# Whole-row accumulating scatters, two in flight, with a per-tile table of waits, in the expert stage of an attention and mixture-of-experts kernel

## The chip, the cores and the metric

The kernel runs on 1 core of a Trainium2 chip. The metric is device microseconds (us) of one execution on that core. Its engines are named as in the profile: PE (TensorE, matmuls), PEld (its weight loads), DVE (VectorE), ACT (ScalarE), POOL (GpSimd) and SP (SyncE). An engine name with a q behind it (PEldq) is its sequencer.

## What is computed

The input is x of 32 x 128 x 512 floats, that is 4096 rows (tokens) of 512 numbers. A cross attention is added to it, and then a mixture of experts; the change concerns the second.

```
x = x + _L0_xcond_ref(_layernorm(x, axis=-1), ctx_2048, ctx_2048, itok_B_779_1933)
x = x + _L0_ffn_ref(_layernorm(x, axis=-1), ...)
...
shared = jax.nn.silu(x @ shared_gate_w) * (x @ shared_up_w) @ shared_down_w
logits = x @ router_w
top_val, top_idx = jax.lax.top_k(logits, K)            # K = 2 of E = 8 experts
probs = jnp.zeros_like(logits).at[...].set(jax.nn.sigmoid(top_val))
xin = probs.T[:, :, None] * x[None]
gu = jnp.einsum('etd,edf->etf', xin, gate_up_w)
h = jax.nn.silu(gate) * up
expert_out = jnp.einsum('eti,eid->etd', h, down_w)
combined = shared + expert_out.sum(axis=0)
```

Each row goes through the shared expert and through the two experts that its logits choose. For the inputs that the reference draws, the eight experts are chosen 1005, 1044, 994, 992, 1021, 1062, 1003 and 1071 times (a count worked out from the reference). In tiles of 128 rows that makes 8, 9, 8, 8, 8, 9, 8 and 9 tiles, together 67.

## The kernel before

The program has three stages, one after the other, with a barrier between them. Each stage is written as one instruction stream per engine, and counting semaphores order the streams against each other.

**attention** (up to about 775 us of the span) writes x after the attention to `x2_dram`.

**route** (to about 1011 us) norms each of the 32 blocks of 128 rows, adds the shared expert, writes the sum to `out`, and lists for each expert the rows that chose it. At its end DVE makes the plan: for each of TILES = 71 tiles its expert (`owner`), its 128 row numbers (`ids`) and its scales. 71 is the most that can be needed (64 full tiles and 7 for the remainders); the four tiles past the 67th have owner E and carry rows with scale 0. In the last tile of an expert the places that are left over are filled with row numbers of the tile ahead of it, also with scale 0. `plan_rows` computes per tile its owner and its place `nth` among the owner's tiles, `plan_values` and `spread_values` spread per-tile numbers from partitions into a row, and `plan_ids` turns the row numbers. The steps of the plan run one by one: the helper `then` waits after each.

**experts** (from about 1011 us to the end) is a pipeline over the 71 tiles. For tile t:

- POOL gathers the 128 rows by an indirect DMA (`gather`, L1571) into a ring of six x buffers;
- ACT norms them (`norm_x`, L1631), PE transposes (`turn`, L1688), ACT and DVE make a high and a low half-precision part (L1638, L1601);
- PE multiplies by the expert's gate and up weights (`gate_up`, L1702, 12 matmuls), ACT and DVE form the hidden tile (L1645, L1608), PE transposes it (L1713), ACT and DVE split it (L1652, L1613), PE multiplies by the down weights (`down`, L1727, 6 matmuls);
- ACT scales the result into one of three y buffers (`copy_y`, L1660);
- POOL adds it to `out` by indirect DMAs that accumulate (`add_y`, L1582).

PE reads the owner of a tile into a register (`value_load`, L1681), twice per tile. POOL has the order add 0, gather 5, add 1, gather 6 and so on, after five gathers. PE has the order gate_up(i), turn(i + 1), down(i - 1), turn_hidden(i). ACT has high_hidden(i - 1), copy_y(i - 2), silu(i), high_xt(i + 1), norm_x(i + 2), so that the copy of y of tile k stands behind the norm of tile k + 3.

A row can be in two tiles: in those of its two experts, and, as a filling, in the last and the last but one tile of one expert. Two additions to one row must not be in flight together. Before, each tile's addition is cut in two halves of 256 numbers per row: the left halves of all rows by one DMA, the right halves by another. Half h of tile i waits until half h of tile i - 1 has landed. The row numbers for halves are `half_ids`, two per row.

Of the kernel before, what the change touches and what calls it, by code (L numbers as in the profile page):

```python
# [38 lines left out]
P = 128  # L39
# [699 lines left out]
HALVES = 2  # L739
# [27 lines left out]
def route(nc, x2_dram, list_dram, down_w, out, keep):  # L767
# [5 lines left out]
    with ExitStack() as ctx:  # L773
# [51 lines left out]
        vals = sb("p_vals", [P, 4, 1], F32)  # L825
        diagonal = sb("p_diagonal", [P, 4, TILES], F32)
# [27 lines left out]
        vals_ps = turn_ps[:, 0:4 * TILES].rearrange("p (k i) -> p k i", k=4)  # L854
# [87 lines left out]
        def _(pool):  # L942
# [28 lines left out]
            def start_list():  # L971
# [29 lines left out]
                for t in range(2):  # L1001
# [5 lines left out]
                G.tensor_copy(entry[:, :, :, 0], iota_i[:, :].rearrange("p (t k) -> p t k", k=TOP))\  # L1007
                    .then_inc(consts, 1)
# [96 lines left out]
        def _(dve):  # L1105
# [55 lines left out]
            def choose(g):  # L1161
# [4 lines left out]
                if g == 0:  # L1166
                    dve.wait_ge(consts, 28)
# [57 lines left out]
            def plan_rows():  # L1225

                owner, first, line, nth, want, other = (row_f[:, k:k + 1] for k in range(6))
# [11 lines left out]
                then(V.scalar_tensor_tensor(other, line, -1.0, want, ALU.add, ALU.add))  # L1239
                then(V.tensor_copy(row_u[:, 0:1], line))  # L1240
                V.tensor_copy(row_u[:, 1:2], other).then_inc(rows_done, 1)

            def plan_values():
# [3 lines left out]
                then(V.tensor_scalar(vals[:, 0], owner, float(E - 1), None, ALU.min))  # L1247
                then(V.tensor_scalar(onehot[:, 0], num_e[:, 0], owner, None, ALU.is_equal))
# [4 lines left out]
                                keep["ident"][:, 0:TILES].rearrange("p (o i) -> p o i", o=1).broadcast_to([P, 4, TILES]),  # L1253
                                vals[:, :, :].broadcast_to([P, 4, TILES]), ALU.mult).then_inc(vals_done, 1)

            def spread_values():
# [4 lines left out]
                then(V.tensor_copy(keep["y_scale"][:, :], vals_ps[:, 3]))  # L1261

            def plan_ids():
# [9 lines left out]
                for h in range(HALVES):  # L1273
                    then(V.tensor_scalar(keep["half_ids"][:, h], listed_ps[:, 0], float(HALVES), float(h), ALU.mult,
                                         ALU.add))
# [125 lines left out]
        def _(pe):  # L1401
# [55 lines left out]
            def rank(g):  # L1457

                p = g % 2
                pe.wait_ge(consts, 28)  # L1460
# [11 lines left out]
            def down_sums():  # L1472
                pe.wait_ge(d_squared, D_CHUNKS)
                pe.wait_ge(consts, 28)
                nc.tensor.matmul(d_norm_ps, ones_32[:, :], d_sums[:, :], start=True, stop=True).then_inc(d_summed, 1)
# [10 lines left out]
            def spread():  # L1486
                pe.wait_ge(vals_done, 1)
                pe.wait_ge(xt_low, B)
                nc.tensor.matmul(turn_ps[:, 0:4 * TILES], ones_32[:, :], diagonal[:, :, :].rearrange("p k i -> p (k i)"),
# [36 lines left out]
def experts(nc, x2_dram, out, keep):  # L1526
# [4 lines left out]
    half_rows = out.rearrange("b p (h d) -> (b p h) d", h=HALVES)  # L1531
# [289 lines left out]
```

## Time and profile before

| what | us |
|---|---|
| median of 3 runs | 1400.55 (1398.55 to 1401.94) |
| the profiled execution | 1397.36 |
| its span in the profile | 1395.6 |
| PE busy in the span | 1207.8 |
| POOL busy in the span | 967.3 |
| expert stage, from the first gather to the end of the span | 384.1 |

The span is what the profiler saw of one execution; 1.8 us lie around it. The expert stage begins with the first gather at 1011.50 us. A clock of 1.00 in the rows below is TensorE's full one, 2.4 GHz.

### The profile page before, as it was taken

Reading aid. Unit: us, or ns where it says so; the run is one execution under the profiler, and the core shown is the slowest. Engines: PE = TensorE matmul, PEld = TensorE weight load, DVE = VectorE, ACT = ScalarE, POOL = GpSimd, SP = SyncE. Lnnn points to the kernel's source line nnn. Section 1 sums busy time; section 2 is a strip of 40 time slices with the busy share of each in tenths; the row PEclk is TensorE's granted clock in tenths of the full one; section 3 lists DMA queues with packets and bytes.
Section 4 is the critical chain, followed back from the end, with each engine's and each line's share of the span. In section 5 each row is a group of like instructions: output and inputs, shape, how many; then the busy total and the mean of one; then the engine's idle time right before and its main releaser. Section 6 shows DMA issues by size and latency. Waiting matters only on the chain. (4 is left out here: it accounts for less than half of the span.)

```text
span 1395.6 us, 27023 instructions
## 1 busy us (share of the span) xinstructions
PE 1207.8 (87%) x9153; PEld 492.8 (35%) x9153; DVE 896.6 (64%) x1401; ACT 902.2 (65%) x1360; POOL 967.3 (69%) x1184
## 2 busy tenths in 40 slices
PE   0797998999899999999996397999589999999994
PEld 0222222222222222322331354555245544444542
DVE  3996998899899989999991364666423333332331
ACT  0486897889799878888886254565145554444542
POOL 5545467865888889999921456666358888887885
PEclk9998999999999999999998588999889999999998
DMA  3378654545555555555543632331146666666664
GB/s 98 95 233 243 195 178 142 153 143 163 152 150 167 148 157 162 166 168 169 150 125 99 226 98 69 89 88 47 55 83 102 104 105 104 105 104 99 103 105 65
DMA packets 140635, 181.68 MB, mean 130 GB/s; under 512 B 32166, under 2 KB 84134, under 8 KB 140504
## 3 DMA queue, kind: packets, MB, share of 16 engines
q1 hardware_dynamic: 110632, 142.26, 34.3%
q0 software_dynamic: 29872, 37.71, 16.5%
q8 instruction: 79, 1.29, 0.4%
q14 instruction: 52, 0.43, 0.1%
HBM read 109.11 MB, written 70.24 MB: 129 GB/s over the span
## 5 line engine op out<-in xcount | busy, mean ns | idle before, releaser
L520 DVE TENSOR_REDUCE neg_max<-score_ps 128x2 f32<-128x1024 f32 x512 | 608.7, 1214 | 77.8 <-PE score_ps L660 72.2
L579 ACT ACTIVATE probs<-score_ps 128x1024 f32<-128x1024 f32 x512 | 520.9, 1025 | 109.3 <-PE score_ps L679 102.6
L698 PE MATMUL o_ps<-probs,v_t 128*32 128x256 f32 x4096 | 334.3, 398 | 17.0 <-ACT o_sb L586 15.3
L1582 POOL DMA_INDIRECT out_dram<-e_y,half_ids_all x142 | 223.3, 1572 | 62.5 <-issue 43.5
L660 PE MATMUL score_ps<-stack 48*128 48x512 f16 x1024 | 206.4, 400 | 53.8 <-DMA stack<-split_dram 33.1
L679 PE MATMUL score_ps<-stack 50*128 50x512 f16 x1024 | 203.9, 395 | 5.9 <-DMA stack<-nm_rows 4.3
L1702 PE MATMUL e_gu_ps<-gate_up,e_xt 128*128 x852 | 197.7, 382 | 4.6 <-issue 2.0
L1631 ACT ACTIVATE e_xn<-e_x,x_shift_all,x_scale_all 128x512 f32<-128x512 f32 x71 | 57.8, 813 | 153.6 <-DMA e_x<-x_dram,ids_all 153.2
L1613 DVE TENSOR_TENSOR e_hid_t<-e_ht_ps,e_hid_t 128x256 f16<-128x256 f32 x71 | 30.2, 425 | 176.6 <-ACT e_hid_t L1652 176.6
L698 PEld LDWEIGHTS o_ps<-probs,v_t 128*32 128x32 f32 x4096 | 83.1, 109 | 164.4 <-issue 156.3
L679 PEld LDWEIGHTS score_ps<-stack 50*128 50x128 f16 x1024 | 49.2, 93 | 206.0 <-issue 102.8
L1702 PEld LDWEIGHTS e_gu_ps<-gate_up,e_xt 128*128 128x128 f16 x852 | 83.4, 98 | 100.3 <-issue 22.9
L1727 PE MATMUL e_down_ps<-down,e_hid_t 128*128 x426 | 104.0, 380 | 7.3 <-ACT e_y L1660 6.0
L660 PEld LDWEIGHTS score_ps<-stack 48*128 48x128 f16 x1024 | 51.1, 94 | 148.0 <-ACT probs L579 74.6
L1571 POOL DMA_INDIRECT e_x<-x_dram,ids_all x71 | 71.2, 1003 | 35.3 <-issue 16.8
L1432 PE MATMUL r_gu_ps<-gate_up,r_xt 128*128 128x512 f16 x384 | 91.3, 389 | 0.0
L403 POOL TENSOR_SCALAR nm_scaled<-neg_max 128x16 f32<-128x16 f32 x64 | 16.4, 256 | 92.0 <-DVE neg_max L520 92.0
L1608 DVE SCALAR_TENSOR_TENSOR e_hid<-e_gu_ps,up_scale_all,e_gate 128x256 f32<-128x256 f32 x71 | 34.4, 484 | 68.1 <-ACT e_gate L1645 68.1
L1066 POOL DMA_INDIRECT list_dram<-p_entry,p_slot x64 | 62.9, 983 | 18.5 <-issue 17.5
L389 POOL TENSOR_SCALAR q_norm<-x_in,moments,q_scale 128x512 f32<-128x512 f32 x32 | 66.5, 2077 | 0.0
L416 POOL TENSOR_TENSOR num<-num,rden_rows 128x512 f32<-128x512 f32 x32 | 40.8, 1275 | 34.1 <-DMA rden_rows<-rden_dram 34.0
L1727 PEld LDWEIGHTS e_down_ps<-down,e_hid_t 128*128 128x128 f16 x426 | 41.3, 97 | 47.8 <-issue 17.2
(230 smaller groups left out, 1613.7 us busy)
## 6 DMA issues: line engine op xcount, KB each, us to landing
stack<-split_dram SPq DMA_DIRECT2D x384, 64.0 KB, 2.3
split_dram<-split_sb SPq DMA_DIRECT2D x64, 256.0 KB, 3.0
o_dram<-o_sb SPq DMA_DIRECT2D x128, 128.0 KB, 3.9
x_in<-in_x_dram SPq DMA_DIRECT2D x32, 256.0 KB, 4.0
ctx_sb<-in_ctx_dram SPq DMA_DIRECT2D x32, 256.0 KB, 4.1
gate_up<-in_L_ffn_gate_up_w_dram SPq DMA_DIRECT2D x8, 1024.0 KB, 6.5
num<-o_dram SPq DMA_DIRECT2D x32, 256.0 KB
x_again<-in_x_dram SPq DMA_DIRECT2D x32, 256.0 KB
```

Of the source, the lines that this page charges most:

```text
L389: nc.gpsimd.tensor_scalar(q_norm[:, :], x_in[:, p], moments[:, 0:1], q_scale[:, 1:2], ALU.subtract, ALU.mult).then_inc(q_normed, 1)
L520: nc.vector.tensor_reduce(neg_max[:, t % 2, pair // 2, :, column_of:column_of + 1], score_ps[:, (2 * n) % SCORE_RING], AX.X, ALU.max, nega ...
L579: nc.scalar.activation(probs[:, n % PROBS_RING], score_ps[:, slot], ACT.Exp, scale=1.0 / SCORE_SCALE)\
L660: last = nc.tensor.matmul(score_ps[:, (2 * n) % SCORE_RING, half], stack[rows, t % 2, 0, pair, g * P:(g + 1) * P], stack[rows, t % 2, 1, p ...
L679: last = nc.tensor.matmul(score_ps[:, (2 * (n + STEPS) + 1) % SCORE_RING, half], stack[rows, t % 2, 1, pair, g * P:(g + 1) * P], stack[row ...
L698: last = nc.tensor.matmul(o_ps[row:row + SLOT, cols], v_t[:, t % 2, g, 2 * pair + half, :], probs[:, n % PROBS_RING, half, q * L // 2:(q + ...
L1066: G.indirect_dma_start(out=entries, out_offset=bass.IndirectOffsetOnAxis(ap=slot[:, g, k, r:r + 1], axis=0), in_=entry[:, GROUP * g + r, k ...
L1432: last = nc.tensor.matmul(gu_ps[:, j % 2], xt[:, j % XT_RING, x_part, c], chunk_16(w16, E * DC + c, w_part), start=(x_part + w_part + c == ...
L1571: nc.gpsimd.indirect_dma_start(out=x[:, i % RING], out_offset=None, in_=x_rows, in_offset=bass.IndirectOffsetOnAxis(ap=keep["ids"][:, i:i ...
L1582: nc.gpsimd.indirect_dma_start(out=half_rows, out_offset=bass.IndirectOffsetOnAxis(ap=keep["half_ids"][:, h, i:i + 1], axis=0), in_=y[:, i ...
L1702: last = nc.tensor.matmul(gu_ps[:, t % 2], xt[:, t % 2, x_part, c], keep["gate_up_16"][:, bass.ds(start, 2 * F)], start=(x_part + w_part + ...
L1727: last = nc.tensor.matmul(down_ps[:, t % 2], hid_t[:, t % 2, h_part, c], keep["down_16"][:, bass.ds(start, D)], start=(h_part + w_part + c ...
```

## The change

Line numbers are those of the kernel before. `HALVES` goes. Each tile is added by one DMA of whole rows, with the row numbers `ids` that the gather uses. There are two semaphores, for even and odd tiles. The addition of tile i waits for that of tile i - 2. Whether it also waits for that of tile i - 1 stands in a table `add_wait` of one number per tile, which POOL reads into a register from tile 3 on. The plan sets the flag for the first tile of an expert, for the last, and for tiles past the last expert. With the counts above, 19 of the tiles 3 to 70 have it: 7, 16, 24, 32, 40, 49, 57 and 66 as last ones, 8, 17, 25, 33, 41, 50 and 58 as first ones, and 67 to 70.

```
 def add_y(i):
+    before = None
+    if i >= 3:
+        before = pool.value_load(keep["add_wait"][0:1, i:i + 1], min_val=16, max_val=8 * (TILES + 1))
     pool.wait_ge(y_done, i + 1)
-    for h in range(HALVES):
-        if i >= 1:
-            pool.wait_ge(y_added[h], 16 * i)
-        nc.gpsimd.indirect_dma_start(
-            out=half_rows,
-            out_offset=bass.IndirectOffsetOnAxis(ap=keep["half_ids"][:, h, i:i + 1], axis=0),
-            in_=y[:, i % 3, D // HALVES * h:D // HALVES * (h + 1)], in_offset=None,
-            compute_op=ALU.add).then_inc(y_added[h], 16)
+    if i >= 2:
+        pool.wait_ge(y_added[i % 2], 16 * (i // 2))
+    if i >= 3:
+        pool.wait_ge(y_added[(i - 1) % 2], before)
+    elif i >= 1:
+        pool.wait_ge(y_added[(i - 1) % 2], 16)
+    nc.gpsimd.indirect_dma_start(
+        out=rows, out_offset=bass.IndirectOffsetOnAxis(ap=keep["ids"][:, i:i + 1], axis=0),
+        in_=y[:, i % 3], in_offset=None, compute_op=ALU.add).then_inc(y_added[i % 2], 16)
...
 def copy_y(t):
     act.wait_ge(down_done, t + 1)
     if t >= 3:
-        for h in range(HALVES):
-            act.wait_ge(y_added[h], 16 * (t - 2))
+        act.wait_ge(y_added[(t - 3) % 2], 16 * ((t - 3) // 2 + 1))
...
 start_list (POOL):
+    G.memset(wait_i[:, 0:1], 0).then_inc(consts, 1)
+    G.iota(wait_i[:, 1:], pattern=[[16, (TILES + 1) // 2], [0, 2]], base=0, channel_multiplier=0)\
+        .then_inc(consts, 1)
...
 plan_rows (DVE):
+    then(V.tensor_scalar(ends[:, 1], ends[:, 0], -1.0, num_p[:, :], ALU.add, ALU.is_equal))
+    then(V.tensor_reduce(last, ends[:, 1], AX.X, ALU.max))
+    then(V.scalar_tensor_tensor(last, nth, 0.0, last, ALU.is_equal, ALU.max))
+    then(V.scalar_tensor_tensor(last, owner, float(E), last, ALU.is_equal, ALU.max))
...
 plan_values (DVE):
+    then(V.tensor_scalar(vals[:, 4], row_f[:, 6:7], 16.0, None, ALU.mult))
...
 spread_values (DVE):
+    then(V.tensor_copy(wait_f[:, :], wait_i[:, :]))
+    then(V.tensor_tensor(keep["add_wait"][:, :], wait_f[:, 0:TILES], vals_ps[:, 4], ALU.add))
...
 plan_ids (DVE):
-    for h in range(HALVES):
-        then(V.tensor_scalar(keep["half_ids"][:, h], listed_ps[:, 0], float(HALVES), float(h), ALU.mult,
-                             ALU.add))
```

The table that `spread_values` spreads has five values per tile in place of four. On POOL, from the add of tile 3, the instructions before are these (`e_y` are the y buffers, `e_x` the x ring, `e_y_added0` and `e_y_added1` the semaphores of the left and right halves):

```order
L1582 DMA out_dram<-e_y,half_ids_all 8192x256 [waits e_y_added0,e_y_done]
L1582 DMA out_dram<-e_y,half_ids_all 8192x256 [waits e_y_added1]
L1571 DMA e_x<-x_dram,ids_all 128x512 [waits e_normed]
L1582 DMA out_dram<-e_y,half_ids_all 8192x256 [waits e_y_added0,e_y_done]
L1582 DMA out_dram<-e_y,half_ids_all 8192x256 [waits e_y_added1]
L1571 DMA e_x<-x_dram,ids_all 128x512 [waits e_normed]
```

And these in the changed kernel, where the two semaphores are those of even and odd tiles:

```order
L1589 TENSOR_LOAD add_wait_all
L1589 ISA x2
L1597 DMA out_dram<-e_y,ids_all 4096x512 [waits e_y_added0,e_y_added1,e_y_done]
L1580 DMA e_x<-x_dram,ids_all 128x512 [waits e_normed]
L1589 TENSOR_LOAD add_wait_all
L1589 ISA x2
L1597 DMA out_dram<-e_y,ids_all 4096x512 [waits e_y_added1,e_y_added0,e_y_done]
L1580 DMA e_x<-x_dram,ids_all 128x512 [waits e_normed]
```

Per tile one accumulating DMA stands where two stood, and a register load with two register instructions stands behind the gather. On DVE, the end of the plan before is:

```order
L1269 CAST ids_all<-r_down_ps 128x71 [waits p_list_turned]
L1270 COPY p_slot_val<-r_down_ps 128x71 [waits p_chain]
L1271 COPY x_scale_all<-r_down_ps 128x71
L1272 COPY x_shift_all<-r_down_ps 128x71 [waits p_chain]
L1274 TENSOR_SCALAR half_ids_all<-r_down_ps 128x71 [waits p_chain] x2
L1277 TENSOR_TENSOR up_scale_all<-up_scale_all,p_prob 128x71 [waits p_prob_done,p_chain]
```

and in the changed kernel, lines moved by ten or more:

```order
L1281 CAST ids_all<-r_down_ps 128x71 [waits p_list_turned]
L1282 COPY p_slot_val<-r_down_ps 128x71 [waits p_chain]
L1283 COPY x_scale_all<-r_down_ps 128x71
L1284 COPY x_shift_all<-r_down_ps 128x71 [waits p_chain]
L1286 TENSOR_TENSOR up_scale_all<-up_scale_all,p_prob 128x71 [waits p_prob_done,p_chain]
```

The two instructions that made `half_ids` are gone from between the copies and the last scales.

## Rows read from the trace of the kernel before

**Rows 1.** Two stretches: length, PE, PEld, DVE, ACT, POOL busy, clock, DMA share, GB/s.

```profile
1053.00:1082.00 29.00, 28.83 (x149) 15.37 (x148) 9.73 (x19) 15.72 (x30) 23.82 (x18) 1.00 0.64 105
1082.00:1197.00 115.00, 110.11 (x544) 56.17 (x541) 35.64 (x67) 57.44 (x114) 94.07 (x69) 1.00 0.63 104
```

**Rows 2.** Waits after 920 us, in total, times, longest.

```profile
ACT e_xn L1631 <- DMA e_x<-x_dram,ids_all: 153.2, 64, 5.6
...
DVE p_ids_f L1265 <- DMA p_listed<-list_dram,p_row_u: 8.1, 1, 8.1
```

**Rows 3.** Order of time, POOL: start, us, line; in brackets the idle time before.

```profile
1101.09 1.58 POOL L1582 DMA_INDIRECT out_dram<-e_y,half_ids_all  x1 [0.30 <-issue]
...
1102.97 1.57 POOL L1582 DMA_INDIRECT out_dram<-e_y,half_ids_all  x1 [0.30 <-issue]
...
1104.85 1.01 POOL L1571 DMA_INDIRECT e_x<-x_dram,ids_all  x1 [0.30 <-issue]
```

**Rows 4.** Order of time, PE: gate_up of tiles 1, 7, 13 and 70.

```profile
1024.12 2.76 PE L1702 MATMUL e_gu_ps<-gate_up,e_xt 128*128 x12 [0.33 <-issue]
...
1053.41 2.76 PE L1702 MATMUL e_gu_ps<-gate_up,e_xt 128*128 x12
...
1081.65 2.76 PE L1702 MATMUL e_gu_ps<-gate_up,e_xt 128*128 x12
...
1372.74 2.76 PE L1702 MATMUL e_gu_ps<-gate_up,e_xt 128*128 x12
```

**Rows 5.** Single lines' durations (ns, min/median/max) and DMA landings (L1582, L1571).

```profile
L1582 POOL DMA_INDIRECT out_dram<-e_y,half_ids_all x142: 1550/1570/1637, 1030.1 to 1388.3; - x142
...
DMA to landing us min/median/max: 3.6/3.8/5.1
...
L1571 POOL DMA_INDIRECT e_x<-x_dram,ids_all x71: 946/1008/1011, 1011.5 to 1365.8; - x71
...
DMA to landing us min/median/max: 3.2/3.4/4.9
...
L1066 POOL DMA_INDIRECT list_dram<-p_entry,p_slot x64: 954/958/1253, 810.3 to 989.7; - x64
...
L1076 POOL DMA_INDIRECT p_listed<-list_dram,p_row_u x2: 1796/1826/1856, 993.6 to 995.8; - x2
...
L1681 PEldq TENSOR_LOAD <-owner_all x142: 295/301/639, 1015.6 to 1376.6; - x142
L1681 PEldq FUSED_REGOPS  x142: 151/151/165, 1016.2 to 1376.9; - x142
```

**Rows 6.** Order of time, ACT: y of tile 0 copied, tile 5 normed.

```profile
1029.15 0.68 ACT L1660 ACTIVATE e_y<-e_down_ps,y_scale_all 128x512 f32<-128x512 f32 x1
...
1037.43 0.81 ACT L1631 ACTIVATE e_xn<-e_x,x_shift_all,x_scale_all 128x512 f32<-128x512 f32 x1
```

**Rows 7.** Order of time, the end: y of tiles 68 and 70, additions from tile 66.

```profile
1367.15 1.58 POOL L1582 DMA_INDIRECT out_dram<-e_y,half_ids_all  x1 [0.30 <-issue]
...
1373.03 0.68 ACT L1660 ACTIVATE e_y<-e_down_ps,y_scale_all 128x512 f32<-128x512 f32 x1
...
1376.21 1.56 POOL L1582 DMA_INDIRECT out_dram<-e_y,half_ids_all  x1 [1.01 <-DMA out_dram<-e_y,half_ids_all]
...
1379.09 0.69 ACT L1660 ACTIVATE e_y<-e_down_ps,y_scale_all 128x512 f32<-128x512 f32 x1 [1.07 <-PE e_down_ps L1727]
1380.76 1.56 POOL L1582 DMA_INDIRECT out_dram<-e_y,half_ids_all  x1 [1.12 <-DMA out_dram<-e_y,half_ids_all]
...
1386.43 1.56 POOL L1582 DMA_INDIRECT out_dram<-e_y,half_ids_all  x1 [2.25 <-issue]
1388.30 1.56 POOL L1582 DMA_INDIRECT out_dram<-e_y,half_ids_all  x1 [0.30 <-issue]
```

**Rows 8.** Order of time, planning: an iota on POOL, half_ids on DVE.

```profile
789.77 0.29 POOL L1000 IOTA p_iota_i<- 128x64 int32 x1
...
1009.31 0.50 DVE L1274 TENSOR_SCALAR half_ids_all<-r_down_ps 128x71 uint32<-128x71 f32 x2
```

More of the change, by code:

```diff
@@ L738 @@
 AHEAD = 4
-HALVES = 2
+VALUES = 5
 XT_RING = 8
@@ L824, in route @@
         onehot = sb("p_onehot", [P, 1, E], F32)
-        vals = sb("p_vals", [P, 4, 1], F32)
-        diagonal = sb("p_diagonal", [P, 4, TILES], F32)
+        vals = sb("p_vals", [P, VALUES, 1], F32)
+        diagonal = sb("p_diagonal", [P, VALUES, TILES], F32)
+        wait_i = sb("p_wait_i", [P, TILES + 2], I32)
+        wait_f = sb("p_wait_f", [P, TILES + 2], F32)
         listed = sb("p_listed", [TILES, 2, P, ENTRY], F32)
@@ L853, in route @@
         d_norm_ps = plan_ps[:, 384:384 + D_CHUNKS]
-        vals_ps = turn_ps[:, 0:4 * TILES].rearrange("p (k i) -> p k i", k=4)
+        vals_ps = turn_ps[:, 0:VALUES * TILES].rearrange("p (k i) -> p k i", k=VALUES)
         listed_ps = down_ps[:, 0, 0:ENTRY * TILES].rearrange("p (k i) -> p k i", k=ENTRY)
@@ L1166, in choose @@
                 if g == 0:
-                    dve.wait_ge(consts, 28)
+                    dve.wait_ge(consts, 30)
                 then(V.tensor_copy(which[:, p], top_idx[:, tiles, 0:TOP]))
@@ L1225, in plan_rows @@
             def plan_rows():
-                owner, first, line, nth, want, other = (row_f[:, k:k + 1] for k in range(6))
+                owner, first, line, nth, want, other, last = (row_f[:, k:k + 1] for k in range(7))
                 dve.wait_ge(ends_done, 1)
@@ L1252, in plan_values @@
                 V.tensor_tensor(diagonal[:, :, :],
-                                keep["ident"][:, 0:TILES].rearrange("p (o i) -> p o i", o=1).broadcast_to([P, 4, TILES]),
-                                vals[:, :, :].broadcast_to([P, 4, TILES]), ALU.mult).then_inc(vals_done, 1)
+                                keep["ident"][:, 0:TILES].rearrange("p (o i) -> p o i", o=1).broadcast_to([P, VALUES, TILES]),
+                                vals[:, :, :].broadcast_to([P, VALUES, TILES]), ALU.mult).then_inc(vals_done, 1)
             def spread_values():
@@ L1459, in rank @@
                 p = g % 2
-                pe.wait_ge(consts, 28)
+                pe.wait_ge(consts, 30)
                 pe.wait_ge(choices_done, g + 1)
@@ L1473, in down_sums @@
                 pe.wait_ge(d_squared, D_CHUNKS)
-                pe.wait_ge(consts, 28)
+                pe.wait_ge(consts, 30)
                 nc.tensor.matmul(d_norm_ps, ones_32[:, :], d_sums[:, :], start=True, stop=True).then_inc(d_summed, 1)
@@ L1530, in experts @@
     x_rows = x2_dram.rearrange("b p d -> (b p) d")
-    half_rows = out.rearrange("b p (h d) -> (b p h) d", h=HALVES)
+    rows = out.rearrange("b p d -> (b p) d")
     with ExitStack() as ctx:
@@ L1561, in experts @@
         y_done = sem("e_y_done")
-        y_added = [sem(f"e_y_added{h}") for h in range(HALVES)]
+        y_added = [sem(f"e_y_added{k}") for k in range(2)]
         block = ctx.enter_context(nc.Block())
@@ L1593, in _ @@
                     gather(i + RING - 1)
-            for h in range(HALVES):
-                pool.wait_ge(y_added[h], 16 * N)
+            for k in range(2):
+                pool.wait_ge(y_added[k], 16 * len(range(k, N, 2)))
         @block.vector
@@ L1657, in copy_y @@
                 if t >= 3:
-                    for h in range(HALVES):
-                        act.wait_ge(y_added[h], 16 * (t - 2))
+                    act.wait_ge(y_added[(t - 3) % 2], 16 * ((t - 3) // 2 + 1))
                 nc.scalar.activation(y[:, t % 3], down_ps[:, t % 2], ACT.Copy, scale=keep["y_scale"][:, t:t + 1])\
@@ L1781, in program @@
         keep["ids"] = sb("ids_all", [P, TILES], U32)
-        keep["half_ids"] = sb("half_ids_all", [P, HALVES, TILES], U32)
+        keep["add_wait"] = sb("add_wait_all", [P, TILES], I32)
         keep["x_scale"] = sb("x_scale_all", [P, TILES], F32)
```

2 lines of the change are left out of this document (1 added, 1 removed).

## The prediction

> **What bounds the kernel now.** I first read the busy times by stretch [rows 1]. From 1082 to 1197 us PE is busy 110.11 of 115 us and POOL 94.07, at the full clock. Neither is idle enough to be free, so shares don't say which of them sets the pace. The order of time does. POOL goes through one tile as 1.58 + 0.30 + 1.57 + 0.30 + 1.01 + 0.30 us, each piece an indirect DMA that it issues or the gap behind one, and begins the next tile at 1104.85 + 1.01 + 0.30 = 1106.16, 5.07 us after 1101.09 [rows 3]. The gaps are put down to issue, not to a wait for another engine. POOL works without pause, and 94 us busy are 82% only because the gaps don't count.
>
> PE alone is faster. Between the starts of gate_up of tiles 7 and 13 lie 28.24 us for six tiles, 4.71 each, and from tile 13 to tile 70 it is 291.09 us for 57 tiles, 5.107 each [rows 4]. From tile 1 to tile 13 it is 57.53 us for 12 tiles, 4.79 each. In the first stretch the five gathers made ahead and the free y buffers let PE run ahead of POOL; then the lead is used up. The waits say the same: ACT waits 153.2 us in 64 pieces for x to land [rows 2], and the norm of x stands ahead of PE's transposes. So the bound of most of the expert stage is POOL's issuing of three indirect DMAs per tile, and PE stands only 0.36 to 0.40 us per tile behind it.
>
> **The change, part by part.**
>
> *The additions on POOL.* One DMA of whole rows stands in for two of half rows. What POOL pays to issue a whole-row accumulating DMA isn't in the trace. From below it is the 1.57 us of the half-row one [rows 5], since it names the same 128 rows; from above it is two of those, 3.14 us, if the cost goes by bytes. The rows speak for the lower end: a gather of 128 rows of 2 KB takes 1.01 us, a scatter of list entries of 16 bytes 0.96 [rows 5], so there the bytes cost nearly nothing. I take 1.57.
>
> *The register load.* It stands behind the gather, ahead of the wait for y. POOL has none in this trace. PE's own takes 0.30 us and its register operations 0.15 [rows 5], so I take 0.45, from below nothing where it runs beside the gather, and twice as much, 0.9, from above. POOL's tile becomes 1.57 + 0.30 + 1.01 + 0.30 + 0.45 = 3.63 us, with the upper value 4.1. Both are under PE's 4.71. The load costs nothing then, as POOL waits for y anyway; its cover is 4.71 - 3.63 = 1.08 us.
>
> *PE's pace.* With POOL out of the way x comes in time and PE sets the pace. 57 tiles at 5.107 us become 57 tiles at PE's own pace. That pace is 4.71 from the six undisturbed tiles and 4.79 from all twelve, in which four have an extra 0.3 us or so that no engine's wait explains. I take 4.73, nearer to the undisturbed stretch: 57 x (5.107 - 4.73) = 21.5 us gained. With 4.79 it is 18.1, and with 4.69, the shortest period in the early stretch, 23.8.
>
> *The waits between additions.* A half-row addition lands 3.8 us after its start, 2.2 after its issue ends; a gather of whole rows 3.4, which is 2.4 after its issue [rows 5]. A whole-row addition moves what the gather moves and reads its target too, so it lands 1.57 + 2.4 = 4.0 us or a little more after its start. I take 4.2. The bounds are 3.8, as now, and 1.57 + 2 x 2.2 = 6.0, where all that comes after the issue doubles. From a landing to the start that it releases pass 0.75 us: the addition at 1376.21 lands at about 1380.0, the next starts at 1380.76 [rows 7]. So a flagged tile starts at the earliest 4.2 + 0.75 = 4.95 us after the one ahead of it, and an unflagged one waits only for the tile before that, 9.4 us back, which has landed.
>
> *Who stands behind that wait.* The gather of tile i + 5 does. A flagged tile is 0.25 us late against PE's 4.71, the second of a pair (last tile of one expert, first of the next) 0.5 us. There is room: y of tile 0 is ready at 1029.83 and x of tile 5 is normed at 1037.43 [rows 6], 7.6 us later, less 0.2 at PE's shortest pace. The addition starts 0.3 after y, its issue and gap take 1.87, the gather lands in 3.4: 5.55 in all. The slack is 1.85 us, and ACT's wait for a free y buffer looks three tiles back, further than any landing reaches. The 15 flags at the experts' borders cost nothing up to a landing of 4.9 us, where a pair is late by 1.85.
>
> For the landing the Trainium skill ("DMA: Bandwidth & Descriptors", Anatomy of one DMA) gives a fit of 2.0 us plus bytes at 436 GB/s, by which 128 KB more would cost 0.30 us. By that estimate the landing would be 4.1 us and the tail below 0.5 us shorter than with my value; the sum doesn't use it.
>
> *The tail.* The last tile of the last expert (66) and the four empty tiles (67 to 70) are flagged, five in a row, and here the chain isn't hidden, since PE no longer has work that others wait for. Before: gate_up of tile 70 starts at 1372.74, y of it is ready at 1379.78 and the span ends at 1395.6: 22.9 us from that gate_up. The last four halves' starts step by 4.55 and 5.67 [rows 7]. After: y of tile 66 is ready two PE periods before y of tile 68 (1373.71), which is 6.07 before y of tile 70, so 15.5 before it. Tile 66 starts 0.28 + 0.25 after its y, four steps of 4.95 follow, the landing takes 4.2 and the closing 3.5 (the last half starts at 1388.30, lands at 1392.1, the span ends at 1395.6). That is 28.0 after y of tile 66, 12.5 after y of tile 70 and 19.6 after gate_up of tile 70: 3.3 us gained. With a landing of 3.8 it is 5.6 gained, with 6.0 it is 7.5 lost (a step of 6.75, tile 66 late by 2.04). The last step before, 5.67, has about 1.1 us that the landing doesn't explain; if it recurs it is off this gain.
>
> *The planning.* Two DVE steps for half_ids go from the chain that ends the plan: 0.50 us [rows 8]. Seven DVE steps come in earlier, each some 0.2 us, 1.5 us together; behind them DVE waits 8.1 us for the list [rows 2], which covers them, and without that cover they would cost their 1.5. The memset and the iota on POOL cost at most 0.4 us (an iota of about this size takes 0.29 [rows 8]) at the beginning of the route stage. Together -0.3, from -0.5 to -0.1.
>
> **The sum.** 21.5 + 3.3 + 0.3 = 25.1 us. The profiled execution took 1397.36 us, its span 1395.6. The median of the runs is 1400.55, 3.2 higher, so a span of 1370.5 is a time of 1372.3 on that execution and 1375.5 against the median. A measurement of this kernel can tell about 0.2%, 2.8 us, from no change.
>
> **The rivals.**
>
> *The issue goes by bytes (slower).* If POOL takes 3.14 us to issue a whole-row addition, its tile is 3.14 + 0.30 + 1.01 + 0.30 + 0.45 = 5.20 us, against 5.07, and POOL is still the bound: 57 x 0.13 = 7.4 us lost. In the tail the landing is then 3.14 + 2.2 = 5.35 and each of four steps 6.1, and from the start of tile 66 to the end it is 4 x 6.1 + 5.35 + 3.5 = 33.3 us, where it is now 28.4, from the start at 1367.15 [rows 7]: 4.9 more. The time would be 1413. It decides from an issue of 3.0 us upward. The gather and the list scatter speak against it; for it speaks that the issue isn't a matter of the number of rows alone, as a gather of 71 whole rows took 1.83 us [rows 5].
>
> *The landing doubles (no change).* At 6.0 us a flagged start is 6.75 behind the last, a pair is late by 4.1 us, 2.3 more than the slack, at seven borders: 16 us of PE's gain go back, and the tail loses 7.5. 21.5 - 16 - 7.5 + 0.3 = -1.7: 1402. At 5.0 us the borders cost 2, the tail 1.5, and 18.3 remain: 1382. The rows give one landing of 5.1 and a largest gather of 4.9 [rows 5], both rare, and the engines' share is 0.63 now [rows 1]; two accumulations and a gather may be under way together. The Trainium skill (same page, Latency and other measured facts) names 0.2 us on average and 2 us at high load for HBM, which would push the landing toward this rival; the rows show it only in such single cases.
>
> *Every tile waits, or PE falls short.* If the table told every tile to wait, each tile would take 4.95 us in place of 4.73: 57 x (5.107 - 4.95) = 9, with tail and plan 12.6, and 1388. About the same comes out if PE's pace is 4.90 under steadily filled queues: 11.8 + 3.6 = 15.4, 1385.
>
> **How the numbers follow.** The forecast, with PE at 4.69 to 4.83 and a landing up to 5, has 0.72; it spans 1370 to 1383. The rival of partial gain has 0.11, the landing that takes all back 0.05, the issue by bytes 0.09, and 0.03 is for something not named, with no change. The predicted time is that of the forecast, 1375.5. The range from 1369 to 1388 takes in the forecast and the partial gains. Faster by over 0.2% are the first two and half of a landing rival's spread: 0.86. Within 0.2%: 0.05. Slower: 0.09.
>
> **What would show it.** In the profile of the changed kernel the accumulating DMA should have about 1.57 us on POOL, 71 of them, and the idle time ahead of them should be put down to ACT's copy of y, about 1 us per tile. ACT's wait for x should fall from 153 us to a few, and gate_up should start every 4.7 us. The landings should be near 4.2, and the last five additions should stand 4.95 apart. The forecast is wrong if the issue takes 3 us, if landings come near 6, or if a period near 5 stays with POOL idle, which would mean that PE's pace was never its own.

## The result, and the profile after

| kernel | median of 5 runs, us | lowest to highest |
|---|---|---|
| before | 1400.32 | 1398.30 to 1401.94 |
| changed | 1391.74 | 1391.35 to 1393.01 |

The ratio is 0.9952, with an interval from 0.9935 to 0.9968: 8.6 us less by the medians, where the forecast had 25.1 and a range that ended at 1388. The sign was right and a third of the gain came. In the two profiled executions the spans are 1395.6 and 1391.3 us, 4.3 apart, since the profile of before came from an execution shorter than any of the five above (1397.36) and that of after from the longest of its five. The expert stage began late in that one: gate_up of tile 1 starts at 1026.38, where before it was 1024.12 [rows 4]. In later runs with the same planning it starts at 1024.15 (once) and 1025.57 (early_twice), so about 2 us here are scatter between executions.

The same two stretches as [rows 1], of the profile after (length, PE, PEld, DVE, ACT, POOL busy, clock, DMA share, GB/s):

```profile
1053.00:1082.00 29.00, 28.02 (x145) 14.93 (x143) 9.60 (x18) 16.18 (x30) 15.18 (x13) 1.00 0.61 109
1082.00:1197.00 115.00, 109.11 (x558) 57.92 (x556) 36.80 (x69) 62.02 (x115) 58.52 (x46) 1.00 0.59 106
```

POOL fell from 94.07 to 58.52 us of 115 and is no longer the bound, as forecast. But PE is busy 109.11 us, no more than before. Something else takes its time. The additions, the gathers and PE's register load, by line (duration in ns, min/median/max, first and last start, then from issue to landing), answer to [rows 5]:

```profile
L1597 POOL DMA_INDIRECT out_dram<-e_y,ids_all x71: 1552/1582/1633, 1032.4 to 1381.4; - x71
...
L1580 POOL DMA_INDIRECT e_x<-x_dram,ids_all x71: 945/982/994, 1013.1 to 1355.3; - x71
...
L1693 PEldq TENSOR_LOAD <-owner_all x142: 295/308/857, 1018.0 to 1371.0; - x142
L1693 PEldq FUSED_REGOPS  x142: 151/151/165, 1018.6 to 1371.4; - x142
```

The issue of a whole-row addition takes 1.58 us (forecast 1.57). Its landing is 4.6/4.9/6.1 us after its start (forecast 4.2). And the register load that PE makes of the owner, 0.30 us at the median, goes up to 0.857; before, the highest was 0.639. Next the waits of the changed kernel (in total, times, longest):

```profile
POOL out_dram L1597 <- ACT e_y L1672: 103.6, 50, 13.2
POOL out_dram L1597 <- DMA out_dram<-e_y,ids_all: 62.7, 21, 4.1
...
PEld e_gu_ps L1714 <- issue: 36.0, 81, 1.2
...
PE e_gu_ps L1714 <- issue: 14.8, 43, 0.6
...
ACT e_xn L1644 <- DMA e_x<-x_dram,ids_all: 6.8, 4, 5.9
```

and of the kernel before, the row that answers to the last:

```profile
PE e_gu_ps L1702 <- issue: 2.0, 8, 0.3
```

POOL now waits for y, as forecast, and ACT's wait for x has gone from 153.2 us [rows 2] to 6.8 in 4 pieces. In its place PE stands ahead of gate_up for 14.8 us in 43 pieces, and the releaser is "issue": nothing that the profile counts as work. The order of time on PE, gate_up of tiles 1, 12, 13, 14, 15 and 70 of the changed kernel, shows the pattern:

```profile
1026.38 2.76 PE L1714 MATMUL e_gu_ps<-gate_up,e_xt 128*128 x12 [0.33 <-issue]
...
1080.58 2.76 PE L1714 MATMUL e_gu_ps<-gate_up,e_xt 128*128 x12 [0.44 <-issue]
...
1085.34 2.76 PE L1714 MATMUL e_gu_ps<-gate_up,e_xt 128*128 x12
...
1090.40 2.76 PE L1714 MATMUL e_gu_ps<-gate_up,e_xt 128*128 x12 [0.35 <-issue]
...
1095.19 2.76 PE L1714 MATMUL e_gu_ps<-gate_up,e_xt 128*128 x12
...
1367.15 2.76 PE L1714 MATMUL e_gu_ps<-gate_up,e_xt 128*128 x12
```

From tile 13 to tile 70 it is 281.81 us for 57 tiles, 4.944 each, where [rows 4] gave 5.107 and the forecast said 4.73. In 62 of the 69 steps from tile 1 on, the step is the length of the load ahead of gate_up plus 4.36 to 4.44 us: 4.70 us with a load of 0.30, 5.11 with one of 0.71, 5.25 with one of 0.86 (from the records of the trace). From tile 1 to tile 13 it is 4.91 per tile, slower than the 4.79 of before. What the load does is seen when the line is asked in a window of one load. The one ahead of the gate_up at 1080.58:

```profile
L1693 PEldq TENSOR_LOAD <-owner_all x1: 725/725/725, 1079.3 to 1079.3; - x1
```

and the one ahead of the gate_up at 1085.34:

```profile
L1693 PEldq TENSOR_LOAD <-owner_all x1: 365/365/365, 1084.4 to 1084.4; - x1
```

The first leaves PE idle for 0.44 us, the second for nothing. Over all 142 loads, what they take above 0.30 us adds up to 16.1 us in the changed kernel and to 2.4 us before (summed over the records of the trace); 50 of them take over 0.4 us, all of them ahead of gate_up; before it was 8. And 69 tiles at 4.94 in place of the 4.71 of an undisturbed stretch are 15.9 us. So the missing pace is the size of the load's stretch. That is a correlation until a load is moved.

The end of the changed kernel, POOL in order of time, with the additions of tiles 66 to 70, and the drain that closes the program:

```profile
1359.09 1.59 POOL L1597 DMA_INDIRECT out_dram<-e_y,ids_all  x1 [2.82 <-DMA out_dram<-e_y,ids_all]
1364.70 1.57 POOL L1597 DMA_INDIRECT out_dram<-e_y,ids_all  x1 [4.02 <-DMA out_dram<-e_y,ids_all]
1370.36 1.55 POOL L1597 DMA_INDIRECT out_dram<-e_y,ids_all  x1 [4.09 <-DMA out_dram<-e_y,ids_all]
1375.98 1.55 POOL L1597 DMA_INDIRECT out_dram<-e_y,ids_all  x1 [4.07 <-DMA out_dram<-e_y,ids_all]
1381.39 1.55 POOL L1597 DMA_INDIRECT out_dram<-e_y,ids_all  x1 [3.86 <-DMA out_dram<-e_y,ids_all]
```

```profile
L1541 POOLq DRAIN  x1: 4638/4638/4638, 1386.4 to 1386.4; - x1
```

The five stand 5.61, 5.66, 5.62 and 5.41 us apart (forecast 4.95), and the drain takes 4.64 us where before it took

```profile
L1532 POOLq DRAIN  x1: 3073/3073/3073, 1392.3 to 1392.3; - x1
```

From gate_up of tile 70 to the end it is 24.15 us: before 22.9 [rows 4, 7], forecast 19.6.

### The profile page after: what moved, and what is told of

Read it like the earlier page. It is cut to its first block and busy times, and to the rows that moved or that the text cites. A ratio compares the mean times of both kernels' runs of the same rounds, so it can differ in the third digit from the quotient of the medians.

```text
span 1391.3 us, 27163 instructions
## 1 busy us (share of the span) xinstructions
PE 1199.4 (86%) x9153; PEld 494.4 (36%) x9153; DVE 897.5 (65%) x1406; ACT 910.3 (65%) x1360; POOL 856.6 (62%) x1115
## 3 DMA queue, kind: packets, MB, share of 16 engines
HBM read 109.11 MB, written 70.24 MB: 129 GB/s over the span
## 5 line engine op out<-in xcount | busy, mean ns | idle before, releaser
L1597 POOL DMA_INDIRECT out_dram<-e_y,ids_all x71 | 112.5, 1585 | 166.3 <-ACT e_y L1672 103.6
L1714 PE MATMUL e_gu_ps<-gate_up,e_xt 128*128 x852 | 197.9, 382 | 16.9 <-issue 14.8
L1658 ACT ACTIVATE e_gate<-e_gu_ps,gate_scale_all 128x256 f32<-128x256 f32 x71 | 33.7, 474 | 145.7 <-PE e_gu_ps L1714 145.7
```

The source lines that it names most:

```text
L1597: nc.gpsimd.indirect_dma_start(out=rows, out_offset=bass.IndirectOffsetOnAxis(ap=keep["ids"][:, i:i + 1], axis=0), in_=y[:, i % 3], in_off ...
L1714: last = nc.tensor.matmul(gu_ps[:, t % 2], xt[:, t % 2, x_part, c], keep["gate_up_16"][:, bass.ds(start, 2 * F)], start=(x_part + w_part + ...
```

## The experiments

Each was compared with runs of the kernel before on the same chip. Steps are those of gate_up, from tile 1 to tile 70 divided by 69. The kernel before had medians of 1398.1 to 1400.3 us beside these runs, so differences between two rows are safer by the ratios than by the medians.

| run | median, us | ratio to before (interval) | step, us |
|---|---|---|---|
| changed kernel | 1391.74 | 0.9952 (0.9935 to 0.9968) | 4.94 |
| once | 1365.39 | 0.9762 (0.9749 to 0.9774) | 4.55 |
| fixed_owner | 1366.65 | 0.9765 (0.9752 to 0.9778) | 4.54 |
| rows_by_sp | 1387.79 | 0.9923 (0.9911 to 0.9935) | 4.93 |
| whole_rows_one | 1438.26 | 1.0278 (1.0263 to 1.0294) | 5.65 (of the additions) |
| once_reversed | 1361.00 | 0.9746 (0.9731 to 0.9762) | 4.60 |
| before_once | 1397.76 | 0.9996 (0.9983 to 1.0009) | 5.04 (kernel before: 5.05) |
| overwrite | 1368.16 | 0.9789 (0.9775 to 0.9803) | 4.72 |
| early_twice | 1367.19 | 0.9772 (0.9755 to 0.9789) | 4.56 |
| reversed_deep | 1355.55 | 0.9699 (0.9683 to 0.9715) | 4.54 |

Three more runs with a probe were single ones: 1394.6, 1367.6 and 1402.27 us.

**once: PE's load moved, and made once per tile.**

```
 def turn(t):
     ...
     last.then_inc(turned, 1)
+    if t < N and t >= 1:
+        owners[t] = owner(t)
+owners = {0: owner(0)}
 def gate_up(t):
-    e = owner(t)
+    e = owners[t]
 ...
 def down(t):
-    e = owner(t)
+    e = owners.pop(t)
```

> The changed kernel, with PE's register load of the owner moved. Gate_up's owner is loaded one step of the loop earlier, behind the transposes of x and ahead of the down matmuls, where loads have taken 0.30 us; the down matmuls reuse that register, so there are 71 loads in place of 142. Theory (the load ahead of gate_up stretches to 0.4 to 0.86 us when a gather is being issued on POOL, and PE stands for it): gate_up starts step by 4.70 to 4.75 us in place of 4.94, so 69 x 0.2 = 14 us less, near 1378; idle time of PE ahead of gate_up falls from 14.8 us to about 2. Rival (the extra 0.2 us per tile is not the load but contention of ACT, DVE or DMA traffic for memory, with the long load only a symptom): the step stays at 4.94 and the time at 1392.

It came to 1365.39, 26 us under the changed kernel and not 14. Register load and gate_up in this run:

```profile
L1693 PEldq TENSOR_LOAD <-owner_all x71: 296/304/937, 1010.7 to 1334.1; - x71
```

```profile
1088.42 2.75 PE L1718 MATMUL e_gu_ps<-gate_up,e_xt 128*128 x12
...
1092.96 2.75 PE L1718 MATMUL e_gu_ps<-gate_up,e_xt 128*128 x12
...
1097.50 2.75 PE L1718 MATMUL e_gu_ps<-gate_up,e_xt 128*128 x12
```

The load is as long as ever at times (20 take over 0.4 us, one 0.937), but gate_up no longer stands directly behind it. The down matmuls do, and lose nothing by it: from tile 13 on every step is 4.54. So the load was on PE's path even at its usual 0.30 us: the 4.71 that I had read as PE's own pace had 0.17 us of it inside. The rival, in which the load is only a symptom, is refuted. The theory was right about the load and too small in size; what it says of the gather fell with rows_by_sp, below.

**early_twice: the place of the load, apart from the number.** The load for gate_up stands right behind the gate_up of the tile before, and `down` keeps its own.

```
     last.then_inc(gu_done, 1)
+    if t + 1 < N:
+        owners[t + 1] = owner(t + 1)
```

> The changed kernel with 142 loads as it stands, but gate_up's owner loaded a tile ahead, right behind the gate_up of the tile before and ahead of the transposes of x; the load ahead of the down matmuls stays. It tells the place of the load from their number. Theory (only the load directly ahead of gate_up is on PE's path): steps of 4.54 to 4.6 as with one load per tile, 1365 to 1368. Rival (each load costs PE, wherever it stands): 4.7 or more per tile, 1377.

The step is 4.56 and the time 1367.19, though 142 loads still take 16.1 us above 0.30 in all, the same as in the changed kernel. Nine of its 34 loads over 0.4 us stand directly ahead of the down matmuls, and from tile 13 to 70 the step is 4.54 even so. Of the two places of the load, only the one directly ahead of gate_up costs time.

**fixed_owner: no load on PE.**

```
-return pe.value_load(keep["owner"][0:1, t:t + 1], min_val=0, max_val=E - 1)
+return OWNERS[t]
```

> The changed kernel without any register load on PE: the expert of each tile is written into the program as it comes out for these inputs, so the result is the same but only for them. It is the floor of PE's pace. Theory: 4.70 us per tile or a little less, as the load's usual 0.45 us goes too, about 1375 to 1378. Rival (contention, not the load): 4.9 per tile, 1390 to 1392.

1366.65 and a step of 4.54: the floor of PE, and the moved load reaches it. My number, 4.70, was again too high by what the usual load costs.

**before_once: the same edit in the kernel before.** The diff is that of once.

> The kernel before with only PE's register load moved and made once per tile. Theory (POOL's issue of three indirect DMAs is the bound before, the load is then hidden behind the wait for x): the step stays 5.07 to 5.11 from tile 13 on, the time within 0.2% of before, at most 3 us less by a shorter tail. Rival (PE's load was part of the bound before too): the step falls under 5.0 and the time to 1390 or less.

No difference (0.9996). From tile 13 to tile 70 it is 290.56 us, 5.098 per tile, and ACT waits 168.1 us in 68 pieces for x. In its first tiles, where POOL does not bind yet, the step is 4.54. So POOL was the bound before and hid what the load costs; the change took POOL away and laid the load bare.

**rows_by_sp: who stretches the load?** In the changed kernel long loads lie beside POOL's gather, and I took it for the cause. Here SP loads rows, and POOL issues additions alone. They are 128 consecutive rows and not the chosen ones, so the kernel leaves out the choice of rows and its result is another; the bytes are the same. SP waits for a free ring buffer and for y of the tile five back, so that the rows of x come at about the moment of the gather.

```
-nc.gpsimd.indirect_dma_start(out=x[:, i % RING], ..., in_=x_rows, in_offset=...ids...)
+nc.sync.dma_start(out=x[:, i % RING], in_=x2_dram[i % B])
```

> The changed kernel with POOL's gather left out: SP loads 128 consecutive rows of x into the same ring by a plain DMA, at about the same moment, so the traffic of x stays and POOL's issuing of the gather goes. The tiles get other rows than the reference asks for. PE's owner loads stay as they are. Theory (issuing the gather on POOL is what the load waits for): the loads ahead of gate_up are 0.30 us throughout, the step is 4.70 to 4.75, about 1378. Rival (the landing of x, or ACT's norm and DVE's op that run beside every long load, stretch it): long loads stay and so does 4.9 per tile, 1390 to 1392.

```profile
L1690 PEldq TENSOR_LOAD <-owner_all x142: 295/308/940, 1012.5 to 1364.8; - x142
```

This theory fell. The long loads stay (46 over 0.4 us, 16.1 us above 0.30 in all, to the tenth what it was) and so does the step, 4.93. POOL's issuing of the gather has no part in it. What was left was the addition, and the transfer of x that follows it: in the runs with whole rows, the long loads were those that began 1.8 to 3 us after an addition's start.

**probe: any load, at any moment.** SP, idle in this stage, loads the owner six times per tile.

```
+@block.sync
+def _(sp):
+    for t in range(N):
+        sp.wait_ge(gu_done, t + 1)
+        for k in range(6):
+            sp.value_load(keep["owner"][0:1, t:t + 1], min_val=0, max_val=E - 1)
```

> The changed kernel with a probe: SP, which is idle in the expert stage, loads the owner into a register six times per tile, after each gate_up. Theory (any register load that falls 2 to 3.3 us after the start of a whole-row addition is long, whatever engine makes it): of SP's 426 loads those in that window of 5 us or so take 0.5 to 0.95 us, a quarter of them, the others 0.30. Rival (only PE's load is long, by what PE, ACT and DVE do around it): SP's loads are 0.30 throughout.

An addition in this run, and what SP and PE take for a load that they start 2.3 and 2.8 us after it, at 1094.83 and 1095.34, and SP for one after 3.6 us:

```profile
1092.52 1.59 POOL L1597 DMA_INDIRECT out_dram<-e_y,ids_all  x1 [1.90 <-ACT e_y L1679]
```

```profile
L1615 SPq TENSOR_LOAD <-owner_all x2: 264/604/943, 1094.3 to 1094.8; - x2
...
L1700 PEldq TENSOR_LOAD <-owner_all x1: 489/489/489, 1095.3 to 1095.3; - x1
...
L1615 SPq TENSOR_LOAD <-owner_all x1: 266/266/266, 1096.1 to 1096.1; - x1
```

Both long ones end at the same moment, 1095.8. Sorted by the time since the last addition's start, SP's 414 loads that have an addition ahead of them (counted over the records of the trace) are:

```
since the addition's start, us   loads   min / mean / max, us
0 to 1.75                          113   0.26 / 0.27 / 0.28
1.75 to 2.0                         23   0.26 / 0.29 / 0.37
2.0 to 2.75                         70   0.42 / 0.77 / 0.97
2.75 to 3.0                         12   0.33 / 0.38 / 0.44
over 3.0                           196   0.26 / 0.27 / 0.57
```

So it isn't PE, nor what ACT and DVE do around its load. A register load, SP's as well as PE's, that meets a window of about a microsecond, which begins 0.4 us after POOL has issued a whole-row addition, is held by up to 0.7 us.

In most tiles a gather follows the addition 1.9 us later, so the gather's data could be the cause too. The end of the same run tells them apart. The addition of tile 66 has no gather behind it. It is shown here, with SP's load 2.33 us after its start and PE's 2.28 us after it:

```profile
1360.91 1.59 POOL L1597 DMA_INDIRECT out_dram<-e_y,ids_all  x1 [2.65 <-DMA out_dram<-e_y,ids_all]
```

```profile
L1615 SPq TENSOR_LOAD <-owner_all x1: 974/974/974, 1363.2 to 1363.2; - x1
...
L1700 PEldq TENSOR_LOAD <-owner_all x1: 957/957/957, 1363.2 to 1363.2; - x1
```

And of SP's 190 loads that start 1.1 to 4.0 us after a gather's start and over 3 us after an addition's, one took 0.57 us, one 0.34 and the others 0.26 to 0.29. So the addition holds loads without a gather, and a gather by itself shows no such hold.

**overwrite and probe_overwrite: is it the adding?** The additions become plain scatters: the rows are written over and the addition is left out. The second kernel has SP's probe as well.

```
-in_=y[:, i % 3], in_offset=None, compute_op=ALU.add).then_inc(y_added[i % 2], 16)
+in_=y[:, i % 3], in_offset=None).then_inc(y_added[i % 2], 16)
```

> The changed kernel with plain scatters of whole rows in place of accumulating ones: the rows are written over, the addition is left out. All waits and flags stay. Theory (the DMA engines' reading of y for the scatter, 2 to 3.3 us after its start, is what a register load waits for; the addition has no part in it): long loads of 0.6 to 0.9 us stay, gate_up's step stays near 4.94, and only the landing may be shorter than 4.9, which would shorten the tail by up to 5 us. Rival (accumulation is what blocks): all loads 0.30, the step 4.70, 14 us less and the tail on top.

> The changed kernel with plain scatters (rows written over, the addition left out) and the probe on SP. In the run with plain scatters only one of PE's loads fell in the time in which the scatter moves its data, and that one took 0.58 us; the others fell past it. Theory (the DMA's reading of whole rows of y is enough to hold a register load): SP's loads that start 1.4 to 2.2 us after a scatter's start, 0.6 us earlier than with additions since the issue is 0.6 shorter, take 0.5 us or more, though for a shorter time than with additions. Rival (the addition is needed): all of SP's loads 0.26 to 0.30.

```profile
L1597 POOL DMA_INDIRECT out_dram<-e_y,ids_all x71: 958/983/1007, 1031.0 to 1359.5; - x71
...
DMA to landing us min/median/max: 2.7/2.8/5.2
```

```profile
L1693 PEldq TENSOR_LOAD <-owner_all x142: 295/301/582, 1016.4 to 1354.2; - x142
```

The run without the probe gave just the numbers that I had put down for the rival: a step of 4.72, 23.6 us less than the changed kernel. My theory's numbers for it missed. Taken alone it would have passed for proof that the adding is the cause. But the issue of a plain scatter is also 0.6 us shorter, so its window is over before PE's load comes. The probe separates the two:

```
since the scatter's start, us    loads   min / mean / max, us
0 to 1.25                           10   0.26 / 0.27 / 0.28
1.25 to 1.75                        68   0.26 / 0.53 / 0.56
1.75 to 2.0                          2   0.43 / 0.46 / 0.50
over 2.0                           334   0.26 / 0.27 / 0.28
```

A plain scatter holds loads too, for a shorter time (0.26 us more than usual, against up to 0.7 with the addition). So a plain scatter of whole rows out of the y buffer is enough, and the addition lengthens the hold and shifts it to where PE's load stands. Which part of the scatter holds the loads isn't shown.

**probe_before: the halves.** The kernel before with the same probe.

> The kernel before with the probe on SP, six register loads per tile. Theory (what holds a load is the data of a scatter, so halves hold it twice per tile and for half as long): loads that start 2.0 to 2.5 us after the start of a half's addition take up to 0.65 us, others 0.26 to 0.30; fewer than one in four are long. Rival (halves hold no load, only whole rows do): at most one or two are over 0.4.

Loads 2.0 to 2.25 us after the start of a half's addition take 0.41/0.54/0.62 us (28 of them), those from 2.5 us on 0.26 to 0.27; of 414, 53 are over 0.35 us, with whole rows 84. 12 of the 53 start 2.0 to 2.3 us after a left half's start, the other 41 1.9 to 2.3 us after a right half's. So each half holds loads, by up to 0.4 us. It cost little before, since PE waited for x anyway and the load seldom fell there.

**whole_rows_one: whole rows without the table, one in flight.** It tells whose the landing of 4.9 us is.

```
-HALVES = 2
+HALVES = 1
```

> The kernel before with only one part of the change: one DMA of whole rows per tile, every addition waits for the one before it, no table, one in flight. Theory (the landing of 4.9 us is the whole-row addition's own, it does not come from two in flight): each step is 4.9 + 0.75 = 5.65 us, which becomes the bound for all 71 tiles, 70 x (5.65 - 5.07) = 40 us slower than before, near 1440. Rival (4.9 comes from two additions in flight together, alone it lands in 4.2): steps of 4.95, about the changed kernel's pace, 1392 or so.

Two additions in mid-stage, and the landing:

```profile
1205.83 1.58 POOL L1582 DMA_INDIRECT out_dram<-e_y,half_ids_all  x1 [2.45 <-DMA out_dram<-e_y,half_ids_all]
...
1211.51 1.59 POOL L1582 DMA_INDIRECT out_dram<-e_y,half_ids_all  x1 [2.82 <-DMA out_dram<-e_y,half_ids_all]
```

```profile
DMA to landing us min/median/max: 4.5/4.8/5.0
```

From the first addition to the last it is 5.65 us each, and the time 1438.26, as expected. The 4.8 to 4.9 us are the whole-row addition's own, with one in flight as with two. Without the second in flight, whole rows cost 2.8%, 39 us; the table is what makes them pay.

**once_reversed: the tail.** The table of waits is built for the reverse order (its iota counts down), and tile t reads column `N - 1 - t` of the plan.

```
+at = lambda t: N - 1 - t
-in_offset=bass.IndirectOffsetOnAxis(ap=keep["ids"][:, i:i + 1], axis=0)
+in_offset=bass.IndirectOffsetOnAxis(ap=keep["ids"][:, at(i):at(i) + 1], axis=0)
...
-G.iota(wait_i[:, 1:], pattern=[[16, (TILES + 1) // 2], [0, 2]], base=0, channel_multiplier=0)
+G.iota(wait_i[:, 1:], pattern=[[-16, (TILES + 1) // 2], [0, 2]], base=8 * (TILES - 3), channel_multiplier=0)
```

> The changed kernel with the register load moved as in the run before, and with the tiles taken in the reverse order, the four empty ones first and the first tile of the first expert last; the table of waits is built for that order. In the forward order the last five additions are flagged in a row and 24.7 us pass from the last gate_up to the end of the span. In the reverse order no addition among the last ones waits for the one just issued. Theory (the tail is the chain of five landings of 4.9 us): 7.0 to y, 0.3, 4.8 for the landing and 3.5 or so for the end make 15.6, so 9 us less than the 1365.4 of the run before, 1356. Rival (the tail is bound by PE's last tiles and the end of the program, not by the chain): 1364 to 1366.

From the last gate_up to the end it is 17.6 us in place of 24.7, 7.1 less, so the chain of flagged additions cost 7.1 us at the end. The 15.6 that I expected took the closing over as 3.5 us, where the drain alone takes 4.6. By the medians the gain is 4.4 us, by the two ratios 2.2, since the first tiles now carry the flags and lost 3.4 (a step of 4.60).

**reversed_deep: a version that beats both.** Six gathers ahead instead of five.

```
-for i in range(RING - 1):
+for i in range(RING):
     gather(i)
 for i in range(N):
     add_y(i)
-    if i + RING - 1 < N:
-        gather(i + RING - 1)
+    if i + RING < N:
+        gather(i + RING)
```

> The reversed kernel with the load once, and six gathers ahead in place of five: gather i + 6 stands behind addition i. In the reversed run gate_up took 4.60 us per tile over 69 tiles against 4.55 forward, 3.4 us in all, as the flagged additions of tiles 1 to 4 hold up the gathers behind them. Theory (the gathers are late there): with one more gather ahead the step is 4.54 throughout, 3 us less than the 1361.0 of the reversed run, 1358. Rival (something else holds PE in the first tiles): 1361.

1355.55 us (1358 expected), 3.0% under the kernel before and, by the two ratios, 2.5% under the changed one, with a step of 4.54 from tile 1 to the last. The last additions, where the last starts without a wait for the one before:

```profile
1337.59 1.55 POOL L1598 DMA_INDIRECT out_dram<-e_y,ids_all  x1 [2.99 <-DMA out_dram<-e_y,ids_all]
1341.70 1.55 POOL L1598 DMA_INDIRECT out_dram<-e_y,ids_all  x1 [2.56 <-DMA out_dram<-e_y,ids_all]
1343.55 1.55 POOL L1598 DMA_INDIRECT out_dram<-e_y,ids_all  x1 [0.30 <-issue]
```

## Why the prediction was wrong, and where it was right

The forecast of 1375.5 us was 16.2 under the median. In the profiled execution, the longest of the five, the span forecast was 1370.5 and the measured one 1391.3, 20.8 more. The parts: the stage began 2.3 us late instead of 0.3 early, 2.5 (mostly scatter); 69 tiles took 340.77 us against 327.1, 13.7; the tail 24.15 against 19.6, 4.6.

**POOL as the bound, and its new tile: right.** The issue took 1.58 us (1.57 forecast), 71 of them, POOL waited for ACT's copy of y, and ACT's wait for x fell from 153.2 to 6.8 us. The rival of an issue by bytes is refuted. before_once shows that POOL, and not PE's load, set the pace before.

**PE's pace, the step that failed.** It said "With POOL out of the way x comes in time and PE sets the pace", and took 4.73 us as that pace. PE did set the pace, at 4.94. The 4.71 of six undisturbed tiles was read as a property of PE, while it was a floor of 4.54 and 0.17 of an unhidden register load, under the timing that the halves happened to give. The row of that load was among those shown, with a maximum of 0.639 us against a median of 0.301, and I took it for a price on POOL only. With whole rows the load meets the hold of the addition in 50 of the 71 tiles, which adds 0.23 us per tile on average. once, early_twice and fixed_owner show that the load ahead of gate_up is all of the difference from 4.54, overwrite gives back the 4.72 with the load in its place and unstretched, and probe shows what stretches it. The four early tiles with "an extra 0.3 us or so that no engine's wait explains" were these: in the trace of before, the loads ahead of gate_up of tiles 4 to 7 took 0.60, 0.64, 0.61 and 0.43 us and the steps 5.03, 5.04, 5.01 and 4.83, close to the same sum of load and 4.40. I set them aside in choosing 4.73. Among the rivals, the size of the result was that of "PE's pace is 4.90 under steadily filled queues" (1385), in the group with a chance of 0.11: the pace was close, the mechanism no more than a guess. The sign named last, "if a period near 5 stays with POOL idle", is the one that came.

**The landing, mis-sized.** Forecast 4.2, measured 4.9; inside the bounds of 3.8 to 6.0. The step added the gather's 2.4 us behind the issue and "a little more" for reading the target; it is 3.3. The runs give the split: a plain scatter of the same rows lands 2.8 us after its start, 1.8 behind its issue, so the addition costs 0.6 us in the issue and 1.5 behind it. The Trainium skill ("DMA: Bandwidth & Descriptors", Anatomy of one DMA) has a fit of 2.0 us plus bytes at 436 GB/s, an estimate of 2.6 for these 256 KB. The plain scatter's 2.8 comes near it, and the accumulating one, at 4.9, doesn't, nor does the gather of as many bytes, at 3.4 before and 4.2 in the changed kernel; the 4.1 that it gave in the prediction was off in the same direction as my value.

**The flags at the borders: right in effect.** A flagged addition stands 5.4 to 5.8 us behind the last, and the second of a pair starts up to 1.86 us after its y, 1.6 later than the usual 0.28. The slack of 1.85 was counted with a gather that lands in 3.4 us. In the changed kernel it takes 4.2, which I hadn't foreseen, and takes 0.8 off the slack, while the slower step of 4.94 gives some back. PE lost nothing by the flags: ACT's wait for x is 6.8 us in all. At a step of 4.54 the slack is smaller: in once ACT waits 36.9 us in 37 pieces, and still only 0.01 us per tile reach PE.

**The tail, wrong in sign.** Forecast 3.3 us gained, measured 1.3 lost. Four steps took 22.3 us in place of 19.8; tile 66 started 0.7 later behind its y, while its y stood 0.8 further ahead, which gave 0.8 back; the last landing took 0.6 more; and the closing, which I carried over as 3.5 us, took 5.1, since the drain of POOL at the end takes 4.64 us instead of 3.07. It is 4.62 to 4.64 in every run with whole-row additions and gathers on POOL, 3.45 in rows_by_sp, whose additions are whole rows too but whose POOL gathers nothing, and 3.25 with plain scatters. So whole rows alone don't make it long, and what does isn't shown.

**The planning** can't be told here: -0.3 us is below the 2 us by which the stage's beginning varies between executions.

## What to carry to other kernels

A register load on an engine's own stream can be on its path even at its shortest. Here it cost 0.17 us per tile ahead of gate_up and nothing ahead of the down matmuls, even when it was stretched; that more work is still running there to cover it is the likely reason, not a tested one. Load such a value a step earlier and once. A bound that is taken away shows what it was hiding: before a pace read from an undisturbed stretch is used, ask what in it is work and what is a gap that merely repeats, and look at the maximum of each short instruction beside its median. And when an experiment shifts the timing as well as the suspected cause, as the plain scatter did, it takes a probe that samples all phases to tell them apart.

## What the runs showed of the hardware

- A register load took 0.26 us on SP, 0.29 on POOL and 0.30 on PE when nothing held it; the first one of an engine in the stage took 0.48 to 0.51. The Trainium skill ("DMA: Bandwidth & Descriptors", Latency and other measured facts) has a floor of about 600 ns for it; here it is half of that, and 0.6 is met only in a hold.
- A scatter of 128 rows out of SBUF holds register loads, those of SP and PE and POOL's own (up to 0.94 us in once): with whole rows and addition, loads starting 2.0 to 2.75 us after its start take 0.42 to 0.97 us; with whole rows written over, those from 1.25 to 1.75 us take 0.53 on average; with half rows and addition, those from 2.0 to 2.25 us take 0.54. Matmuls beside it aren't slowed: the step of once is 4.54 us in nearly every tile. That agrees with the Trainium skill ("SBUF — State Buffer", SBUF: two separate sides), by which engines and DMA reach SBUF by ports of their own. By which path the register load goes and where it queues isn't shown.
- A gather of 128 rows into SBUF showed no such hold: of 190 loads 1.1 to 4.0 us after its start and clear of the addition's window, 188 took 0.26 to 0.29 us. It landed after 4.2 us beside whole-row additions, after 3.4 beside half-row ones and beside plain scatters.
- An accumulating scatter costs more than a plain one of the same rows: 1.58 against 0.98 us of issue on POOL, and 4.9 against 2.8 us to the landing. Two in flight land no later than one (4.9 and 4.8).
- POOL's drain at the end of the program took 3.07 us after half-row additions, 4.62 to 4.64 after whole-row ones, 3.45 after whole-row ones without gathers on POOL, and 3.25 after plain scatters.
